# New start slots, engine owners and PSUM banks for all steps of a four-layer graph kernel

## The chip, the cores and the metric

The kernel runs on one Trainium2 chip, on 8 cores. Each core works on 4 of the 32 graphs and shares nothing with the others but the weights, which each core loads for itself. The metric is the device time of the slowest core, in microseconds. Before the change the median of 3 runs is 140.66 us (140.15 to 141.32).

## The reference

For each graph there are x (256 nodes by 256 features) and a symmetric 0/1 adjacency matrix adj. Four layers follow, each on a normalised and rectified input and each with a residual. Cut to what is computed:

```
h = relu(layernorm(x))
# layer 0: one weight per node, softmax over the nodes
q, k = split(h @ Wqk.T); v = h @ Wv.T
w = softmax(sum((q @ k.T / 8) * adj, -1), over nodes);   x = x + w * v
# layer 1: attention, 8 heads of 32, scores multiplied by 2*adj, not masked
q, k, v = h @ W.T + b
x = x + (softmax(q @ k.T * 32**-0.5 * (adj + adj)) @ v) @ Wo.T + bo
# layer 2: mean over neighbours
x = x + adj @ (h @ W + b) / sum(adj)
# layer 3: edge weights T = A*exp(leaky(sj + si + ab)) / row sum, 3 hops
H = h @ Wk[0] + (T h) @ Wk[1] + (T T h) @ Wk[2] + biases;   x = x + relu(H)
```

Everything is 32-bit. Precise products are made of a rounded part and a remainder: a step X_hi makes the rounded part, X_lo the remainder, and TensorE multiplies hi*hi, lo*hi and hi*lo.

## The kernel before

The work of each graph is cut into steps with names: stats, moments, rstd and norm make a layer norm (stats and moments always on VectorE, rstd always on GpSimd); turn0, turn1 and turn3 transpose the normalised x on TensorE; xt_hi (ScalarE) and xt_lo (VectorE) bring the transposed x out of PSUM in two parts; steps that end in _mm and _ml are matmuls, of the hi parts first and of the mixed products after them; adj_turn transposes adj; near_mm, w_own, w_all, w_max, w_exp, w_prob are the node weights of layer 0, x1 is its result; q1, k1, v1, scores, masked, neg, exp, heads_turn, pt, context, r_turn and c are the attention; x2, u2, x3, xw0 to xw2, alpha, y1, hid and x_out are what follows. Most steps occur once for each of graphs 0 to 3; masked, neg, exp, heads_turn and pt occur 8 times for each graph.

Three tables written by hand into the file say all that a planner would. DUE (line 28) gives each step of each graph a slot. steps_in_order (line 126) sorts all steps by slot, and each engine walks that one list, skipping the steps that aren't its own. So a slot is an order and no time at which anything happens: an engine issues its steps in the order of their slots, and each begins when the semaphores it waits for have come. A step that waits holds up everything behind it on its engine. OWNER (line 89) has one letter for each graph (for pt, one for each of 32 heads): V for VectorE, S for ScalarE, G for GpSimd. FIRST_BANK (line 99) gives each product its PSUM bank of 8, and uses_before (line 152) makes TensorE wait, ahead of a step, until the bank's last user has been read out by the step that FREED_BY names.

The engines' loops begin at lines 334 (SyncE, all loads and stores), 376 (GpSimd), 487 (ScalarE), 595 (VectorE) and 918 (TensorE). Ahead of its first four steps out of ON_TENSOR, TensorE makes IDLE = (21, 5, 2, 2) transposes of the identity (line 964) whose results nobody reads. The layer norm of layer 0 is norm0: VectorE at line 719, GpSimd at line 443. The later ones are at lines 725 (VectorE), 505 (ScalarE) and 449 (GpSimd), for example:

```
elif step == f"norm{n}":
    pool.wait_ge(*done(f"rstd{n}", g))
    for r in range(NT):
        last = nc.gpsimd.tensor_scalar(x_norm(g)[:, r, :], x_in(n, g)[:, r, :], mean_neg[:, g, n, r:r + 1],
                                       rstd[:, g, n, r:r + 1], ALU.add, ALU.mult)
```

Of the kernel before, what the change touches and what calls it, by code (L numbers as in the profile page):

```python
# [1141 lines left out]
```

How the kernel before makes its waits and increments, by code:

```python
        @block.sync  # L334
# [15 lines left out]
                    sp.dma_start(v0_in[:, g, :], w_v0[g * P:(g + 1) * P, :]).then_inc(s_v0[g], 16)  # L350
                if step == "load_w":
                    sp.dma_start(early[g], w_src[W_NAMES[g]].rearrange("(k p) n -> p k n", p=P)).then_inc(s_weights[g], 16)
                if step == "load_bqk":
                    for n, src in enumerate((b_q1, b_k1)):
                        sp.dma_start(bias_in[KT * n:KT * (n + 1), :], src.rearrange("(k p) -> k p", p=P))\
                            .then_inc(s_bias_in, 16)
                if step == "load_bv":
                    sp.dma_start(bv_row[:, :], row(b_v1)).then_inc(s_bv_in, 16)
                if step == "load_rows":
                    sp.wait_ge(s_weights[len(W_NAMES) - 1], 16)
                    for dst, src in ((o_row, b_o1), (b2_row, b2)):
                        sp.dma_start(dst[:, :], row(src)).then_inc(s_rows_in, 16)
                if step == "load_edge":
# [5 lines left out]
                    for n in range(HOPS):  # L369
                        sp.dma_start(edge_rows[:, 1 + n], b_k3[n:n + 1, :].broadcast_to([P, D])).then_inc(s_edge_in, 16)
                if step == "store":
                    sp.wait_ge(*done("x_out", g, h))
                    sp.dma_start(out[g, h * P:(h + 1) * P, :], x_even[:, g, h]).then_inc(s_stored, 16)
            sp.wait_ge(s_stored, 16 * 2 * G)
# [224 lines left out]
            def then(ins):  # L599
                made[0] += 1
                ins.then_inc(s_made, 1)
                dve.wait_ge(s_made, made[0])
```

## Time and profile before

| | |
|---|---|
| median of 3 runs | 140.66 us (140.15 to 141.32) |
| profiled execution, its own time | 140.84 us |
| span of its slowest core (5), first to last instruction | 139.0 us |
| spans of the 8 cores | 137.5 to 139.0 us |
| TensorE matmul busy | 128.6 us, 92% |
| VectorE busy | 118.0 us, 85% |
| ScalarE busy | 91.8 us, 66% |
| GpSimd busy | 72.0 us, 52% |
| DMA | 7.29 MB, 6.03 read and 1.05 written |

The span is the slowest core's; the profiled execution's own time is 1.84 us above it, which is what lies around the first and last instruction. In the rows further down, a timeline row has start, length, engine, line, operation, the names written and read and their shapes, the number of instructions, and in brackets the idle time of the engine before it and what ended it. A group row has the busy time and the mean in ns of one instruction behind the bar. Matmuls overlap, so that the length of one is more than the distance to the next. PE is TensorE, DVE VectorE, ACT ScalarE, POOL GpSimd.

### The profile page before, as it was taken

The numbers are of one execution on the slowest core, as the hardware profiler recorded it, in microseconds if no ns is written. First come the engines' busy times: TensorE is split into PE (matmuls) and PEld (weight loads), VectorE is DVE, ScalarE is ACT, GpSimd is POOL, SyncE is SP. The second block draws the span as 40 slices with busy tenths as digits, with TensorE's granted clock in tenths as the row PEclk, the third lists the DMA queues.
The fourth block names the chain that finished last, engine by engine and source line by source line (L and its number), as shares of the span: only waits on it lengthen the run. The fifth ranks groups of instructions, "written<-read, shape, count | busy, mean of one in ns | idle before, by whom it ended". The sixth has DMA issues, their size and how long they took to land.

```text
span 139.0 us, 3420 instructions; the slowest of 8 cores (137.5 to 139.0 us)
## 1 busy us (share of the span) xinstructions
PE 128.6 (92%) x1131; PEld 116.5 (84%) x1131; DVE 118.0 (85%) x409; ACT 91.8 (66%) x253; POOL 72.0 (52%) x150
## 2 busy tenths in 40 slices
...
GB/s 111 142 328 291 173 285 49 105 195 64 7 2 0 0 5 2 0 5 0 0 0 5 5 0 5 0 0 5 0 0 0 51 29 2 0 39 42 0 11 139
DMA packets 7672, 7.29 MB, mean 52 GB/s; under 512 B 740, under 2 KB 7528, under 8 KB 7656
## 3 DMA queue, kind: packets, MB, share of 16 engines
q1 hardware_dynamic: 7656, 7.08, 20.3%
...
HBM read 6.03 MB, written 1.05 MB: 51 GB/s over the span
## 4 chain that ended last, share of the span: by engine, by line
PE 79%; POOL 7%; DVE 6%; ACT 3%; issue 2%; DVEq 0%; POOLq 0%; ACTq 0%
PE work L937 44%; PE work L923 15%; PE work L1042 6%; PE work L1057 6%; PE work L964 3%; POOL spare L443 2%; POOL rstd L435 2%; PE work L1030 1%; PE work L1065 1%; DVE x_odd L637 1%; PE work L954 1%; POOL adj_hl L391 1%; ACT xt_hl L510 1%; ACT adj_t L514 1%; POOL spare L449 1%
## 5 line engine op out<-in xcount | busy, mean ns | idle before, releaser
L541 ACT ACTIVATE heads<-heads,s_neg 128x256 f32<-128x256 f32 x64 | 31.8, 503 | 4.4 <-POOL s_neg L422 4.3
L804 DVE CUSTOM_DVE_ANT_0 heads<-work,adj_n 128x256 f32<-128x256 f32 x64 | 23.4, 417 | 0.5 <-PE work L1042 0.4
L937 PE MATMUL work<-w_v,xt_hl 128*128 128x256 f32 (+2 forms) x108 | 19.2, 323 | 0.7 <-ACT xt_hl L510 0.6
L937 PE MATMUL work<-w_h,xt_hl 128*128 128x256 f32 (+1 forms) x144 | 19.4, 283 | 0.0
L937 PEld LDWEIGHTS work<-w_v,xt_hl 128*128 128x128 f32 x108 | 16.1, 200 | 2.1 <-issue 1.8
L923 PE MATMUL work<-ident,heads 128*128 128x128 f32 x128 | 17.9, 276 | 0.0
L937 PEld LDWEIGHTS work<-w_h,xt_hl 128*128 128x128 f32 x144 | 17.8, 189 | 0.0
L923 PEld LDWEIGHTS work<-ident,heads 128*128 128x128 f32 x128 | 14.2, 140 | 2.6 <-issue 2.5
L510 ACT ACTIVATE xt_hl<-work 128x512 fp32r<-128x512 f32 x12 | 7.0, 596 | 11.4 <-PE work L923 11.3
L937 PE MATMUL work<-left_hl,adj_hl 128*128 128x258 f32 (+1 forms) x96 | 13.7, 286 | 0.8 <-ACT left_hl L589 0.8
L551 ACT ACTIVATE heads<-work 128x512 f32<-128x512 f32 x25 | 14.1, 589 | 0.0
L422 POOL TENSOR_SCALAR s_neg<-s_top 128x2 f32<-128x2 f32 x32 | 6.2, 197 | 13.4 <-DVE s_top L804 13.0
L937 PEld LDWEIGHTS work<-left_hl,adj_hl 128*128 128x128 f32 x96 | 12.2, 189 | 0.9 <-DVE spare L637 0.9
L435 POOL TENSOR_TENSOR rstd<-var_eps,half 128x2 f32<-128x2 f32 x16 | 12.0, 748 | 1.3
L541 ACT ACTIVATION_READ_ACCUMULATOR heads<-heads,s_neg 128x1 f32 x64 | 12.4, 194 | 0.0
L730 DVE SCALAR_TENSOR_TENSOR xt_hl<-work,xt_hl 128x512 fp32r<-128x512 f32 x12 | 8.1, 681 | 3.0 <-ACT xt_hl L510 3.0
L1042 PE MATMUL work<-k_cols,q_cols 32*128 32x256 f32 x128 | 9.2, 399 | 1.0 <-ACT q_cols L534 0.8
L923 PE MATMUL work<-ident,spare 128*128 128x128 f32 x48 | 7.2, 275 | 2.2 <-POOL spare L443 1.7
L709 DVE BATCH_NORM_STATS2 stats<-x_odd 128x6 f32<-128x256 f32 x24 | 8.9, 414 | 0.1
L386 POOL TENSOR_TENSOR x_even<-x_odd,b_row 128x256 f32<-128x256 f32 x8 | 6.2, 793 | 4.8 <-DVE x_odd L849 4.8
L391 POOL TENSOR_TENSOR adj_hl<-spare,adj_hl 128x256 fp32r<-128x256 f32 x6 | 4.5, 775 | 7.3 <-DVE adj_hl L838 5.9
L1042 PEld LDWEIGHTS work<-k_cols,q_cols 32*128 32x128 f32 x128 | 5.9, 184 | 2.7 <-ACT q_cols L534 1.0
(144 smaller groups left out, 300.8 us busy)
## 6 DMA issues: line engine op xcount, KB each, us to landing
...
```

Of the source, the lines that this page charges most:

```text
L386: last = nc.gpsimd.tensor_tensor(dst[:, r, :], src[:, r, :], row[:, :], ALU.add)
L435: last = nc.gpsimd.tensor_tensor(rstd[:, g, n], var_eps[:, g, n], half[:, :], ALU.pow)
L510: nc.scalar.activation(flat(xt_hl[:, g, 0]), whole(f"turn{n}", g), ACT.Relu)\
L541: last = nc.scalar.activation(row_slot(g, h)[:, at], row_slot(g, h)[:, at], ACT.Exp, bias=s_neg[:, g, h, r:r + 1], accum_out=s_sum[:, g, r ...
L551: nc.scalar.activation(col_slot(g, h), whole("heads_turn", g, h), ACT.Copy).then_inc(signal(step, g, h), 1)
L709: last = nc.vector.bn_stats(stats[:, g, r], x_in(n, g)[:, r])
L730: nc.vector.scalar_tensor_tensor(out=flat(xt_hl[:, g, 1]), in0=whole(f"turn{n}", g), scalar=0.0, in1=flat(xt_hl[:, g, 0]).bitcast(F32), op ...
L804: last = nc.vector.tensor_tensor_reduce(row_slot(g, h)[:, r * N:(r + 1) * N], scores_ps(g, h)[:, r * N:(r + 1) * N], adj_n[:, g, r, :], SC ...
L923: last = nc.tensor.transpose(dst[:, k * 256 + r * P:k * 256 + (r + 1) * P], src(r, k), ident[:, :])
L937: last = nc.tensor.matmul(dst[:, r], lhs(p, k, r), rhs(q, k, r), start=begins, stop=ends)
L1042: last = nc.tensor.matmul(scores_ps(g, h * STRIPS + i)[:, r * N:(r + 1) * N], q_cols[at, g % 2, h, r * P:(r + 1) * P], k_cols[at, g % 2, h ...
L1057: last = nc.tensor.matmul(halves("context", g, N)[i * HD:(i + 1) * HD, h], v_rows[:, g, k, head * HD:(head + 1) * HD], col_slot(g, head)[: ...
```

## The change

No instruction's form is new and no function is touched. The three tables have new values: the slots of all steps (so each engine's order), the owners of 26 kinds of steps and the banks of all products. The loads have the same slots as before, so SyncE issues them in the same order; each store stands behind its x_out as before. Of the owners, norm0 goes from GVGV to VVVV, norm2 from GSGG to VSSS, x2_bias from GGGG to GVGV, r from VVVV to VSSS, alpha_lo from GGGV to VGVV; and VectorE copies 12 of the 32 turned heads (pt) out of PSUM instead of 7. The diff, cut to the slots that the prediction speaks of, the owners and some of the banks:

```diff
@@ DUE @@
-    "stats0_a": (301,), "moments0_a": (346,), "norm0_a": (365,), "stats0": (406, 946, 1157, 1535),
-    "moments0": (451, 1024, 1261, 1636), "norm0": (475, 1052, 1393, 1758), "rstd0": (529, 1204, 1299, 1686),
-    "turn0": (541, 1214, 1564, 1961), "qk_hi": (566,), "qk_lo": (598,), "xt0_hi": (605, 1283, 1628, 2030),
-    "v0_hi": (654, 706), "xt0_lo": (667, 1355, 1698, 2093), "qkp_mm": (674,), "v0_lo": (727, 752), "qkp_ml": (764,),
-    "adj_turn": (825, 1170, 1607, 1917), "qk0": (829, 1602, 2144, 2479), "v0_mm": (869, 1353, 1755, 2100),
-    "adj_t": (889, 1234, 1677, 1981), "adj_hi": (952, 1332, 1778, 2184), "v0_ml": (963, 1493, 2004, 2340),
-    "near_mm": (1010, 1655, 2240, 2543), "adj_lo": (1023, 1501, 1975, 2291), "w_own": (1224, 1824, 2386, 2699),
-    "bias_turn": (1257,), "split_hi": (1385, 1277, 1726, 1836, 2237, 2352, 2336, 2519),
-    "w_all": (1280, 1895, 2441, 2785), "bias_cols": (1311,), "w_max": (1322, 1939, 2590, 2860),
...
+    "stats0_a": (301,), "moments0_a": (346,), "norm0_a": (365,), "stats0": (446, 946, 1112, 1526),
+    "moments0": (491, 1024, 1213, 1652), "norm0": (510, 1052, 1240, 1702), "rstd0": (515, 1056, 1694, 1812),
+    "qk_hi": (566,), "turn0": (600, 1130, 1415, 1873), "qk_lo": (607,), "v0_hi": (621, 711),
+    "xt0_hi": (664, 1194, 1478, 2007), "v0_lo": (667, 772), "qkp_mm": (734,), "xt0_lo": (755, 1358, 1592, 2148),
+    "qkp_ml": (834,), "v0_mm": (879, 1274, 1550, 2195), "qk0": (899, 1549, 1897, 2454),
+    "v0_ml": (973, 1458, 1778, 2357), "adj_turn": (1020, 1735, 1691, 2016), "adj_t": (1084, 1803, 1852, 2080),
+    "near_mm": (1174, 1916, 2073, 2526), "adj_hi": (1178, 1901, 1954, 2182), "adj_lo": (1229, 2337, 2081, 2278),
+    "split_hi": (1356, 1246, 1686, 1863, 2129, 2332, 2671, 2504),
+    "split_lo": (1551, 1408, 1767, 1938, 2367, 2518, 2844, 2681), "w_own": (1418, 2088, 2207, 2765),
+    "w_all": (1529, 2173, 2336, 2909), "w_max": (1668, 2244, 2530, 2963), "w_exp": (1738, 2290, 2606, 3008),
+    "w_prob": (1827, 2427, 2701, 3091), "x1": (1931, 2563, 2869, 3196), "stats1": (2021, 2802, 2996, 3480),
+    "bias_turn": (2060,), "moments1": (2125, 2947, 3075, 3676), "bias_cols": (2141,),
+    "rstd1": (2224, 2987, 3107, 3829), "norm1": (2355, 3106, 3250, 3983), "turn1": (2474, 3225, 3914, 4176),
+    "xt1_hi": (2557, 3289, 4002, 4240), "k1_mm": (2626, 3548, 4082, 4758), "xt1_lo": (2642, 3547, 4098, 4441),
...
-    "turn1": (2500, 3120, 3867, 3910), "xt1_hi": (2572, 3184, 3931, 3980), "xt1_lo": (2639, 3248, 4107, 4047),
-    "k1_mm": (2643, 3329, 4048, 4893), "k1_ml": (2738, 3423, 4281, 5031), "k1": (2805, 3554, 4379, 5729),
-    "v1_mm": (2807, 3594, 6263, 5209), "v1_ml": (2901, 3776, 6357, 5464), "q1_mm": (2948, 3954, 4143, 4583),
-    "v1": (2969, 4166, 6425, 5544), "q1_ml": (3043, 4419, 4372, 4678), "q1": (3110, 4564, 4457, 5656),
-    "scores": (3205, 3470, 4726, 5511, 6008, 6586, 7278, 7631),
-    "masked": (3850, 3486, 3417, 3349, 3699, 3633, 4310, 3979, 5074, 4869, 4937, 5006, 5982, 5655, 5724, 5853, 6221,
...
+    "k1_ml": (2721, 3690, 4220, 5489), "q1_mm": (2768, 3453, 4405, 4311), "k1": (2788, 3756, 4294, 5695),
+    "q1_ml": (2862, 3780, 4500, 4940), "q1": (2930, 3879, 4567, 5451), "v1_mm": (2931, 3359, 6214, 5845),
+    "v1_ml": (3026, 3642, 6309, 5983), "scores": (3073, 3958, 4590, 5278, 5678, 6356, 6945, 7849),
+    "v1": (3135, 3709, 6389, 6091),
+    "masked": (3606, 3343, 3411, 3275, 4157, 4226, 4373, 4501, 4908, 4735, 5037, 5166, 5627, 5490, 5559, 5422, 5835,
...
-    "xw0_bias": (10128, 11101, 12094, 12582), "hid": (10295, 10255, 11649, 11688, 12680, 12720, 12943, 12903),
-    "x_out": (10368, 10334, 11821, 11788, 12854, 12820, 13016, 12982),
-    "store": (10373, 10339, 11826, 11793, 12859, 12825, 13021, 12987),
+    "y1_mm": (9994, 11263, 12246, 12436), "y1_ml": (10089, 11358, 12341, 12529),
+    "a_inv": (10156, 11425, 12408, 12597), "y1": (10194, 11526, 12495, 12635), "y1_hi": (10286, 11664, 12586, 12726),
+    "y1_lo": (10357, 11778, 12715, 12793), "hid_mm": (10372, 12057, 12660, 12842),
+    "hid_m1": (10608, 12175, 12818, 12936), "hid": (11738, 10682, 12195, 12235, 12854, 12894, 13040, 13000),
+    "x_out": (11914, 10787, 12369, 12335, 12933, 12967, 13113, 13080),
+    "store": (11919, 10792, 12374, 12340, 12938, 12972, 13118, 13085), "hid_m0": (11637, 12152, 12794, 12960),
@@ OWNER @@
-    "qk_hi": "V", "qk_lo": "V", "v0_hi": "SS", "v0_lo": "VG", "split_hi": "SVSSSVSS", "split_lo": "VVGGGGVG",
-    "adj_t": "SSSS", "adj_hi": "SSSS", "adj_lo": "GGGV", "norm0_a": "V", "norm0": "GVGV", "qk0": "VVSS",
-    "x1_bias": "GGGG", "norm1": "SGSV", "q1": "SSVS", "k1": "SVVS", "pt": "SVSSSVSSVVSSVSSSSSVVSSSSSSSSSSSS",
-    "s_wide": "GVVG", "r": "VVVV", "c_hi": "VSVV", "c_lo": "GGVV", "x2_bias": "GGGG", "norm2": "GSGG",
-    "norm3": "VSGS", "alpha": "VVVV", "alpha_hi": "SVVS", "alpha_lo": "GGGV", "xw1": "VSVS", "y1_hi": "SSVS",
-    "y1_lo": "VVVV", "xw0": "SSVS", "xw0_bias": "VGVG",
+    "qk_hi": "S", "qk_lo": "V", "v0_hi": "SV", "v0_lo": "GG", "split_hi": "SSSVSVSS", "split_lo": "GGVGVGGG",
+    "adj_t": "SSSS", "adj_hi": "VSSS", "adj_lo": "GGGV", "norm0": "VVVV", "qk0": "VSVS", "x1_bias": "GGGG",
+    "norm1": "SSGV", "q1": "SSSS", "k1": "SSVV", "pt": "SSSSVVSVVSSSSVSVVVSSSSVVSSSSVVSS", "s_wide": "GGGV",
+    "r": "VSSS", "c_hi": "SVVS", "c_lo": "GGVV", "x2_bias": "GVGV", "norm2": "VSSS", "norm3": "GGVV",
+    "alpha": "VVVV", "alpha_hi": "SSVS", "alpha_lo": "VGVV", "xw1": "VSSS", "y1_hi": "SSSS", "y1_lo": "GVVV",
+    "xw0": "SVSS", "xw0_bias": "GVGG", "norm0_a": "V",
@@ FIRST_BANK @@
-    "bias_turn": (6,), "adj_turn": (0, 4, 6, 6), "turn0": (0, 5, 7, 7), "qkp_mm": (1,), "v0_mm": (2, 0, 4, 2),
-    "turn1": (6, 6, 6, 0), "q1_mm": (7, 7, 4, 1), "k1_mm": (7, 5, 5, 7), "v1_mm": (6, 1, 6, 2),
-    "scores": (7, 0, 1, 4, 6, 4, 2, 3, 2, 3, 6, 5, 3, 6, 5, 4, 2, 6, 1, 5, 6, 1, 4, 5, 2, 7, 1, 0, 1, 4, 3, 7),
...
+    "bias_turn": (2,), "adj_turn": (4, 0, 1, 1), "turn0": (0, 5, 0, 0), "qkp_mm": (1,), "v0_mm": (2, 6, 4, 1),
+    "turn1": (3, 5, 7, 5), "q1_mm": (3, 4, 4, 6), "k1_mm": (0, 0, 4, 4), "v1_mm": (0, 2, 6, 4),
+    "scores": (3, 6, 7, 4, 3, 2, 0, 1, 5, 3, 2, 0, 5, 3, 2, 0, 6, 1, 3, 2, 5, 1, 0, 3, 7, 2, 3, 0, 1, 2, 5, 4),
...
```

## Rows read from the trace of the kernel before

**Rows 1.** Spans of the cores: microseconds, mean granted TensorE clock.

```profile
core 1: 138.5 us, clock 0.995
...
core 4: 138.0 us, clock 0.995
core 5: 139.0 us, clock 0.987
```

**Rows 2.** The page, busy time by engine: us, share of the span, instructions.

```profile
PE 128.6 (92%) x1131; PEld 116.5 (84%) x1131; DVE 118.0 (85%) x409; ACT 91.8 (66%) x253; POOL 72.0 (52%) x150
```

**Rows 3.** Stretches of cores 4 and 5, busy us of each engine, clock, DMA share, GB/s.

```profile
core 4: us, PE busy (x) PEld busy (x) DVE busy (x) ACT busy (x) POOL busy (x), PEclk, DMA share, GB/s
...
20.00:25.00 5.00, 4.87 (x33) 4.54 (x32) 4.71 (x19) 4.27 (x12) 5.00 (x8) 1.00 0.30 56
...
core 5: us, PE busy (x) PEld busy (x) DVE busy (x) ACT busy (x) POOL busy (x), PEclk, DMA share, GB/s
...
20.00:25.00 5.00, 4.88 (x25) 4.49 (x24) 3.24 (x16) 2.68 (x6) 4.85 (x9) 0.71 0.44 105
```

**Rows 4.** Stretches, core 5: the clock column of one microsecond.

```profile
20.00:21.00 1.00, 1.00 (x5) 1.00 (x5) 1.00 (x9) 1.00 (x3) 1.00 (x2) 0.50 0.99 325
```

**Rows 5.** Timeline of TensorE, core 5, the first 37 us.

```profile
4.60 1.53 PE L964 MATMUL work<-ident 128*128 128x128 f32 x7
...
14.00 2.32 PE L937 MATMUL work<-w_v,xt_hl 128*128 128x384 f32 x12 [0.32 <-ACT xt_hl L510]
18.05 0.66 PE L923 MATMUL work<-ident,spare 128*128 128x128 f32 x4 [1.73 <-POOL spare L443]
18.54 0.60 PE L923 MATMUL work<-ident,adj_n 128*128 128x128 f32 x4
18.98 1.35 PE L1030 MATMUL work<-qk,adj_t 128*128 128x65 f32 x8
20.09 2.91 PE L937 MATMUL work<-w_v,xt_hl 128*128 128x384 f32 x8
...
33.50 1.60 PE L937 MATMUL work<-xt_hl,w_q 128*128 128x256 f32 x12
...
36.28 1.15 PE L1042 MATMUL work<-k_cols,q_cols 32*128 32x256 f32 x16 [0.75 <-ACT q_cols L534]
```

**Rows 6.** Timeline of GpSimd, core 5.

```profile
8.13 0.96 POOL L414 TENSOR_TENSOR w_v<-heads,w_v 128x256 fp32r<-128x256 f32 x1 [0.91 <-ACT w_v L500]
...
14.84 3.16 POOL L443 TENSOR_SCALAR spare<-x_even,moments 128x256 f32<-128x256 f32 x2
```

**Rows 7.** Groups by line and shape, whole span.

```profile
L510 ACT ACTIVATE xt_hl<-work 128x512 fp32r<-128x512 f32 x12 | 7.0, 596 | 11.4 <-PE work L923 11.3
...
L505 ACT ACTIVATE spare<-x_odd,mean_rstd,rstd 128x256 f32<-128x256 f32 x10 | 5.5, 599 | 0.2
...
L815 DVE COPY heads<-work 128x512 f32<-128x512 f32 x7 | 4.7, 683 | 0.0
```

**Rows 8.** Timeline of VectorE, core 5.

```profile
10.55 0.62 DVE L719 TENSOR_SCALAR spare<-x_even,moments 128x256 f32<-128x256 f32 x2
...
12.85 0.39 DVE L655 CAST w_k<-heads 128x512 fp32r<-128x512 f32 x1
...
27.30 0.97 DVE L655 CAST w_h<-heads 128x512 fp32r<-128x512 f32 x1
...
41.86 1.18 DVE L725 TENSOR_SCALAR spare<-x_odd,moments,rstd 128x256 f32<-128x256 f32 x2
```

**Rows 9.** Timeline of TensorE, core 5, late stretch.

```profile
115.59 0.63 PE L923 MATMUL work<-ident,spare 128*128 128x128 f32 x4 [0.36 <-POOL spare L449]
...
130.79 2.08 PE L937 MATMUL work<-left_hl,adj_hl 128*128 128x258 f32 x16
133.63 1.66 PE L937 MATMUL work<-left_hl,adj_hl 128*128 128x256 f32 x12 [0.76 <-ACT left_hl L589]
```

**Rows 10.** Timeline of VectorE, core 5, the end.

```profile
135.96 0.75 DVE L915 SCALAR_TENSOR_TENSOR x_even<-spare,x_odd 128x256 f32<-128x256 f32 x2
```

More of the change, by code:

```diff
@@ L61 @@
-    "edge_weights": (4773,), "s_inv": (4787, 6289, 8024, 8933), "s_wide": (4820, 6374, 8107, 8970),
-    "r_turn": (5078, 6448, 8176, 9077), "r": (5143, 6554, 8283, 9157), "c": (5484, 6872, 8412, 9391),
-    "c_hi": (5605, 7298, 8483, 9462), "c_lo": (5657, 7369, 8529, 9587), "x2_mm": (5749, 7445, 8590, 9560),
[3 rows of a table removed]
-    "h_lo": (6675, 8628, 9330, 10506), "u2_ml": (6958, 8874, 9844, 10664), "u_hi": (7051, 8958, 9989, 10758),
[9 rows of a table removed]
-    "e_exp": (9194, 10705, 11781, 12083), "alpha": (9260, 10772, 11855, 12193),
@@ new lines @@
+    "split_lo": (1551, 1408, 1767, 1938, 2367, 2518, 2844, 2681), "w_own": (1418, 2088, 2207, 2765),
+    "w_all": (1529, 2173, 2336, 2909), "w_max": (1668, 2244, 2530, 2963), "w_exp": (1738, 2290, 2606, 3008),
+    "w_prob": (1827, 2427, 2701, 3091), "x1": (1931, 2563, 2869, 3196), "stats1": (2021, 2802, 2996, 3480),
+    "bias_turn": (2060,), "moments1": (2125, 2947, 3075, 3676), "bias_cols": (2141,),
[6 rows of a table added]
+    "masked": (3606, 3343, 3411, 3275, 4157, 4226, 4373, 4501, 4908, 4735, 5037, 5166, 5627, 5490, 5559, 5422, 5835,
+        6152, 6220, 6321, 6776, 6579, 6511, 6648, 7680, 7126, 7263, 7194, 8129, 8258, 8061, 8406),
@@ new lines @@
+    "neg": (3940, 3435, 3503, 3366, 4284, 4440, 4612, 4596, 5000, 4827, 5129, 5258, 5719, 5628, 5650, 5612, 5991,
+        6244, 6312, 6497, 6868, 6671, 6602, 6739, 7772, 7217, 7354, 7286, 8221, 8349, 8152, 8497),
+    "exp": (4051, 3488, 3586, 3389, 4307, 4463, 4641, 4739, 5023, 4850, 5152, 5300, 5833, 5734, 5931, 5635, 6030,
+        6275, 6374, 6521, 6914, 6767, 6668, 7111, 7803, 7508, 7410, 7311, 8289, 8387, 8175, 8535), "orow": (3675,),
+    "x1_bias": (4456, 4144, 3689, 4300),
+    "heads_turn": (4267, 3871, 3736, 3827, 4547, 4714, 4852, 4896, 5445, 4987, 5402, 6074, 6031, 5940, 6118, 5802,
+        6171, 6523, 6858, 6771, 7164, 6902, 6814, 7254, 7973, 7641, 7553, 7510, 8508, 8551, 8370, 8689),
@@ new lines @@
+    "edge_dots": (3806, 3900, 4569),
+    "pt": (4406, 4150, 3830, 3953, 4652, 4818, 4949, 4977, 6450, 5251, 5525, 6177, 6128, 6032, 6226, 5903, 7065,
+        6716, 7062, 6865, 7262, 7013, 6905, 7475, 8050, 7754, 7656, 7607, 8572, 8632, 8486, 8753),
+    "tail_rows": (3956,), "edge_shares": (4713,), "e_const": (4804,), "s_inv": (4878, 6289, 7392, 8692),
+    "edge_weights": (4894,), "s_wide": (4911, 6328, 7425, 8771), "r_turn": (5030, 6480, 7597, 9036),
+    "context": (5074, 5191, 6567, 6684, 7393, 7684, 8252, 8827), "r": (5106, 6619, 7705, 9099),
@@ L86 @@
+    "c": (5298, 6845, 7822, 9262), "c_hi": (5398, 6965, 7893, 9334), "c_lo": (5469, 7016, 7939, 9405),
[4 rows of a table added]
+    "u_hi": (7902, 8662, 9873, 10699), "u_lo": (8000, 8843, 9988, 10821), "x3_mm": (8111, 8733, 10136, 10795),
[10 rows of a table added]
+    "alpha_hi": (9785, 11002, 12020, 12347), "alpha_lo": (9904, 11074, 12065, 12435),
[4 rows of a table added]
+    "x_out": (11914, 10787, 12369, 12335, 12933, 12967, 13113, 13080),
+    "store": (11919, 10792, 12374, 12340, 12938, 12972, 13118, 13085), "hid_m0": (11637, 12152, 12794, 12960),
 }
 OWNER = {
-    "qk_hi": "V", "qk_lo": "V", "v0_hi": "SS", "v0_lo": "VG", "split_hi": "SVSSSVSS", "split_lo": "VVGGGGVG",
```

13 lines of the change are left out of this document (1 added, 12 removed), and 41 rows, old and new, of tables (DUE, FIRST_BANK).

## The prediction

> **What bounds the kernel now.** I read the spans of the cores first, then the page's busy times, the timeline of each engine over the first 37 us, the stretches of all cores there, and last the timelines of the end.
>
> TensorE is busy for 128.6 us of 139.0, VectorE for 118.0 [rows 2]. The order of TensorE's work doesn't change its sum, so the change can only move what TensorE waits, what its clock costs, and the last steps behind its last matmul. Such losses stand almost all in the first 37 us. The largest: turn0 of graph 2 starts at 18.05 after 1.73 us of idling, released by GpSimd's norm0 [rows 5], two instructions that took 3.16 us together [rows 6]. On VectorE the same step of graph 1 took 0.62 [rows 8]. The second loss follows it: the granted clock then falls to 0.50 [rows 4], the lower of its two levels, 1.2 GHz, after TensorE had idled and begun again. Eight matmuls take 2.91 us where twelve of the same shape took 2.32 before [rows 5]; at that pace eight are 1.55, so the clock costs about 1.36. This happens on core 5 but not on core 4: 25 matmuls against 33 in the same 5 us [rows 3]. It explains why core 5 is at 139.0 and core 4 at 138.0; core 1 reached 138.5 without it (its mean clock is 0.995) [rows 1]. So of the clock's 1.36 only 0.5 can be won on the slowest core. The third: 0.75 ahead of the first scores at 36.28 [rows 5]. After that two waits are left, 0.36 ahead of turn3 of graph 2 and 0.76 ahead of the last hid_mm [rows 9].
>
> **The change, part by part.** The loads keep their order and no DMA is moved against another; the stores follow their x_out. I go along the new order with durations of the trace; slots serve as order alone.
>
> (a) First 14 us. norm0 of graph 0 goes from GpSimd to VectorE and would be ready earlier, but TensorE is in its identity transposes until 6.13 [rows 5]: nothing is won. The second v0_hi copy moves to VectorE, ahead of xt0_lo, and waits there for its load; xt0_lo, qk0 and the layer norm of graph 1 are queued behind it, so qkp_ml waits, about 0.2 to 0.4. Both v0_lo are now GpSimd's, at 0.96 each [rows 6]; the second follows the VectorE copy and ends near 8.9, so v0_mm starts near 9.2. v0_mm and v0_ml now stand ahead of adj_turn; turn0 of graph 1 comes at about 11.4 with a gap of some 0.3, near_mm of graph 0 at 12.0, v0_mm of graph 1 at 12.8.
>
> (b) turn0 of graph 2. Ahead of its norm0 VectorE has stats (about 0.7) and the short adj_hi and moments, from 11.4 on; adj_hi waits for adj_t at 11.9. norm0 then starts near 12.8 and needs 0.62 [rows 8], which ends ahead of TensorE's v0_mm of graph 1 (12.8 plus 1.5). So turn0 starts at 14.3 instead of 18.05.
>
> (c) From there to the first scores. Six groups of transposes at 0.44 from start to start (18.54 to 18.98 [rows 5]) are 2.6; three near_mm at 1.1 (18.98 to 20.09) 3.3; the rest of v0 (a third of graph 1's twelve, all of graphs 2 and 3) 2.33 times 2.1 or 4.9; k1, q1 and v1 of graph 0 at 1.5 (twelve took 1.60 [rows 5] and overlap their neighbour) 4.5; four w_all and bias_turn at 0.2, 1.0. That is 16.3. With 0.6 of short waits (w_own, norm0 of graph 3, norm1 of graph 0 on ScalarE), the scores start at 14.3 + 16.3 + 0.6 = 31.2. Before, they start at 36.28: 5.1 earlier. But turn1 of graph 1 is no longer ahead of them (0.44), so 4.6 on core 5, and 3.3 on a core whose clock didn't fall.
>
> (d) What is late next. The new order has turn1 of graph 1 right behind the first scores, waiting for ScalarE's norm1 (two of 599 ns [rows 7]), and behind it v1_mm of graph 1, for which nothing stands between but ScalarE's xt1_hi (596 ns [rows 7]). I take 0.3 and 0.9 of idling: 1.2 lost, everything on TensorE's queue being behind it. Bounds: 0, if norm1 is early and the matmuls' overlap hides the copy, and 1.8, two norm instructions and a copy. Net of (a) to (d): 2.1 on cores like 1 and 4, 3.4 on core 5.
>
> (e) The middle and the end. By the counts of the owners and the durations of their steps in the trace VectorE gets about 1.8 us more, GpSimd 4 less, ScalarE 1.6 more; five more pt copies on VectorE are 5 times 0.683 [rows 7], three r fewer give back most of it. VectorE has 21 us of idle time in the span [rows 2], so I cost that at nothing; were the cover gone, it would be up to 1.8. The wait of 0.36 for a GpSimd norm [rows 9] goes, as norm3 of graph 2 is VectorE's; a wait of 0.8 for y1_hi, now of graph 2, stays, the last two y1 being side by side. At the end, from the last y1_ml on, VectorE has y1, two y1_lo, four hid and four x_out in a row, about 0.4 longer than the traced finish, in which two hid and two x_out lie ahead of the last matmuls ([rows 9, 10]: y1_ml, hid_mm of graph 3 at 133.63, last x_out from 135.96). Sum: 0, between 0.7 won and 0.9 lost.
>
> **One rule against the sum.** norm0 of graph 2 will now run beside GpSimd's adj_lo. The trace has such steps on VectorE in two sizes: a cast of 512 columns took 0.39 and 0.97, two norm instructions 0.62 and 1.18 [rows 8]. So an unlucky one costs 0.57; at 12.8 it still ends at 14.0, ahead of 14.3, hence 0 in the sum. The Trainium skill (SBUF — State Buffer, section "SBUF: two separate sides") says that VectorE in a two-port mode or with two SBUF inputs and GpSimd lock a shared port pair exclusively for a whole instruction, the loser being blocked. By that rule each of the two norm instructions could wait out a GpSimd instruction; the rows agree in that the longer sizes exist, and show smaller amounts than two whole waits.
>
> **The sum.** Slowest core: the larger of 138.5 - 2.1 = 136.4 and 139.0 - 3.4 = 135.6. The profiled execution lies 1.84 above its span (140.84 against 139.0): 138.2. The median of the runs is 0.18 below the profiled execution; I say 138.1.
>
> **The rivals.** (1) Collisions on the way: the lengthening of 0.57 hits not one hidden step but the VectorE queue again and again. The new order has about ten single-input SBUF steps on VectorE (norm0, norm2, norm3, adj_hi, split_hi). For it: two of four such rows are of the long size. Against it: most of these steps have slack. Four on the path are 2.3: 140.4; chance 0.16. The Trainium skill's section named above (SBUF — State Buffer, "SBUF: two separate sides") describes this very mechanism. (2) The clock falls all the same, from the new gap around turn1 of graph 1 or the one at 11 us. For it: it fell on a core after one gap of 1.73. Against it: the new gaps are 0.9 at most, and core 4 idled as long without it. Plus 1.36: 139.5; chance 0.10. (3) Slower: banks. VectorE frees the bank of 12 turned heads instead of 7, each behind masked steps in its in-order queue; if TensorE waits about 0.68, one copy, for each of the 12 in the attention, that is 8 us on the path, less the 2.1 won: 144. It decides against the change from 6 such waits on (4.1 less 2.1 is 2.0). Against it: with 7 such copies [rows 7] the trace has no TensorE wait over 0.3 between 37 and 100 us. Chance 0.07. (4) The change does nothing, because turn0 of graph 2 is not what holds the head: then 140.7; I give it 0.02, as the row names GpSimd's norm as the releaser.
>
> **How the numbers follow.** The forecast has 0.65. Its own range is 136.4 (no gaps in (d), 0.7 won in (e), 138.2 - 1.2 - 0.6) to 139.4 (0.6 more in (d), 0.9 lost in (e), rounded down as both together are unlikely). To hold 8 in 10 the range reaches to the first and second rival: 136.3 to 140.4. About 1% is what a measurement of this kernel can tell from no change, here 139.25 to 142.07. Faster by more: 0.64 of the forecast, 0.02 of the first rival, 0.04 of the second, 0.70. Slower by more: 0.07 of the banks and 0.01 of the first, 0.08. The rest, 0.22, is within 1%.
>
> **What would show it.** Right: turn0 of graph 2 starts near 14.3, the first scores near 31, the granted clock stays at 1.00 to the end on all cores, TensorE has a wait released by ScalarE's xt1_hi just before 34. Wrong: VectorE's norm0 rows over 1.2 on graph 2, turn0 of graph 2 after 15.5, TensorE waits with pt copies as releasers, or a middle part, from the first scores to the last x_out, over 101.5 us (before: 36.28 to 136.71, with turn1 of graph 1 outside it). The last would mean that I took the new middle as good as the old one with too little reason.

## The result, and the profile after

The changed kernel's median is 138.81 us (138.67 to 139.01, 4 runs), the kernel before beside it 140.99 over four runs. One of those four took 142.61 us in a slower state that any kernel falls into at times, and the ratio, which leaves such runs out, is 0.9871, 95% interval 0.984 to 0.9902. Run once more later the changed kernel gave 0.9822 [0.9748, 0.9895], from two runs. It is faster by 1.0 to 1.6%. Forecast were 138.1 us, in a range of 136.3 to 140.4. The spans of four of the eight cores, with the mean granted clock:

```profile
core 0: 136.4 us, clock 0.994
core 1: 135.0 us, clock 0.999
...
core 4: 136.8 us, clock 1.000
core 5: 136.3 us, clock 1.000
```

Against [rows 1] core 1 won 3.5 us, core 4 1.2 and core 5 2.7. The slowest core changed from 5 to 4, seven of the eight lie between 136.3 and 136.8, and no core has the lower clock in the head any more. The profiled execution took 138.67 us, 1.87 above its span. The page of the changed kernel, its busy line and the engines' and lines' shares of the chain that ended last:

```profile
PE 128.0 (94%) x1131; PEld 115.8 (85%) x1131; DVE 119.2 (87%) x413; ACT 94.8 (69%) x256; POOL 66.8 (49%) x141
...
PE 76%; POOL 10%; DVE 6%; ACT 4%; issue 2%; DVEq 0%; POOLq 0%
PE work L938 44%; PE work L924 14%; PE work L1058 6%; PE work L1043 6%; PE work L965 4%; POOL rstd L436 3%; POOL adj_hl L392 2%; PE work L1066 1%; ACT spare L506 1%; POOL w_k L392 1%; POOL w_q L392 1%; POOL w_o L392 1%; DVE spare L911 1%; ACT xt_hl L511 1%; PE work L955 1%
```

Lines stand one further down than before. TensorE has the same 1131 matmuls. VectorE has 1.2 us more work than in [rows 2] (counted were 1.8), ScalarE 3.0 more (1.6) and GpSimd 5.2 less (4). Yet GpSimd's share of the chain is 10%, where the page of the kernel before has 7%, and its lines have changed: no norm any more, but more of rstd and of adj_lo (adj_hl), and the low halves of the weights (w_k, w_q, w_o), nearly all of it in the head.

The timeline of TensorE, core 4, the counterpart of [rows 5] (start, us, engine, line, operation, idle before it and its releaser):

```profile
9.45 1.20 PE L938 MATMUL work<-w_v,xt_hl 128*128 128x256 f32 x8
...
11.62 0.60 PE L924 MATMUL work<-ident,spare 128*128 128x128 f32 x4
12.47 1.11 PE L1031 MATMUL work<-qk,adj_t 128*128 128x65 f32 x8 [0.25 <-ACT adj_t L515]
13.39 1.64 PE L938 MATMUL work<-w_v,xt_hl 128*128 128x384 f32 x8
14.86 0.60 PE L924 MATMUL work<-ident,spare 128*128 128x128 f32 x4
...
26.24 0.63 PE L924 MATMUL work<-ident,spare 128*128 128x128 f32 x4 [1.15 <-ACT spare L506]
...
32.43 1.15 PE L1043 MATMUL work<-k_cols,q_cols 32*128 32x256 f32 x16
33.83 0.63 PE L924 MATMUL work<-ident,spare 128*128 128x128 f32 x4 [0.25 <-ACT spare L506]
35.23 0.95 PE L938 MATMUL work<-w_v,xt_hl 128*128 128x256 f32 x6 [0.78 <-ACT xt_hl L511]
...
129.49 1.18 PE L938 MATMUL work<-left_hl,adj_hl 128*128 128x256 f32 x8 [0.65 <-ACT left_hl L590]
130.87 2.17 PE L938 MATMUL work<-left_hl,adj_hl 128*128 128x256 f32 x16 [0.20 <-DVE left_hl L902]
```

turn0 of graph 2 starts at 14.86 instead of 18.05 and without a wait. The first scores start at 32.43 instead of 36.28, 3.85 earlier. That sets a core beside another, whose clock had fallen. Core 4 itself, in the kernel before:

```profile
18.31 0.66 PE L923 MATMUL work<-ident,spare 128*128 128x128 f32 x4 [1.73 <-POOL spare L443]
...
35.23 1.15 PE L1042 MATMUL work<-k_cols,q_cols 32*128 32x256 f32 x16 [0.76 <-ACT q_cols L534]
```

So the same core won 3.45 up to turn0 of graph 2 and 2.80 up to the first scores; core 5 won 4.23 up to them (36.28 to 32.05). A new wait of 1.15 stands ahead of turn1 of graph 0, at 26.24. Its origin shows only when the chain is followed over three engines. ScalarE's norm1 begins at 25.01 and was idle for GpSimd:

```profile
25.01 1.09 ACT L506 ACTIVATE spare<-x_odd,mean_rstd,rstd 128x256 f32<-128x256 f32 x2 [0.84 <-POOL mean_rstd L439]
```

and GpSimd, on the same core 4, works without a pause from 12.96 until then:

```profile
12.96 1.48 POOL L392 TENSOR_TENSOR adj_hl<-adj_t,adj_hl 128x256 fp32r<-128x256 f32 x2 [0.89 <-DVE adj_hl L864]
14.40 1.48 POOL L392 TENSOR_TENSOR w_k<-heads,w_k 128x256 fp32r<-128x256 f32 x2
15.84 1.44 POOL L392 TENSOR_TENSOR w_q<-heads,w_q 128x256 fp32r<-128x256 f32 x2
17.36 0.24 POOL L435 TENSOR_SCALAR var_eps<-moments 128x2 f32<-128x2 f32 x1
17.68 1.44 POOL L436 TENSOR_TENSOR rstd<-var_eps,half 128x2 f32<-128x2 f32 x1
...
21.51 1.42 POOL L392 TENSOR_TENSOR adj_hl<-adj_t,adj_hl 128x256 fp32r<-128x256 f32 x2
...
23.42 1.10 POOL L436 TENSOR_TENSOR rstd<-var_eps,half 128x2 f32<-128x2 f32 x1
24.61 0.36 POOL L439 TENSOR_TENSOR mean_rstd<-mean_neg,rstd 128x2 f32<-128x2 f32 x1
```

The power on two columns takes 0.70 where nothing disturbs it. Here it took 1.44 and 1.10, and the moments it needed for graph 0's second norm were there at 21.98, while adj_lo of graph 2, whose reader (the aggregation) comes much later, was still ahead of it. On core 1 the same two powers took 0.69 each, norm1 began earlier, the wait is 0.21 (turn1 at 24.48), and the span is 135.0. Of the 1.8 us between the two cores 0.94 is this wait, which is 1.15 on the other seven cores; 0.82 was there before it (near_mm of graph 0 at 11.65 and 12.47).

### The profile page after: what moved, and what is told of

It reads as the page before. It is cut to its first block, busy times and chain, and to the rows that moved or that the text cites. A ratio compares the mean times of both kernels' runs of the same rounds, so it can differ in the third digit from the quotient of the medians.

```text
span 136.8 us, 3415 instructions; the slowest of 8 cores (135.0 to 136.8 us)
## 1 busy us (share of the span) xinstructions
PE 128.0 (94%) x1131; PEld 115.8 (85%) x1131; DVE 119.2 (87%) x413; ACT 94.8 (69%) x256; POOL 66.8 (49%) x141
## 4 chain that ended last, share of the span: by engine, by line
PE 76%; POOL 10%; DVE 6%; ACT 4%; issue 2%; DVEq 0%; POOLq 0%
PE work L938 44%; PE work L924 14%; PE work L1058 6%; PE work L1043 6%; PE work L965 4%; POOL rstd L436 3%; POOL adj_hl L392 2%; PE work L1066 1%; ACT spare L506 1%; POOL w_k L392 1%; POOL w_q L392 1%; POOL w_o L392 1%; DVE spare L911 1%; ACT xt_hl L511 1%; PE work L955 1%
## 5 line engine op out<-in xcount | busy, mean ns | idle before, releaser
L938 PE MATMUL work<-w_v,xt_hl 128*128 128x256 f32 (+2 forms) x108 | 18.2, 309 | 0.8 <-ACT xt_hl L511 0.8
L423 POOL TENSOR_SCALAR s_neg<-s_top 128x2 f32<-128x2 f32 x32 | 7.0, 221 | 20.9 <-DVE s_top L805 20.8
L938 PEld LDWEIGHTS work<-w_v,xt_hl 128*128 128x128 f32 x108 | 15.0, 189 | 1.2 <-DVE x_odd L638 1.0
L436 POOL TENSOR_TENSOR rstd<-var_eps,half 128x2 f32<-128x2 f32 x16 | 12.7, 793 | 1.3
L552 ACT ACTIVATE heads<-work 128x512 f32<-128x512 f32 x20 | 11.4, 588 | 0.3 <-PE work L924 0.3
L387 POOL TENSOR_TENSOR v_rows<-v_rows,bk_row 128x256 f32<-128x256 f32 x6 | 4.3, 735 | 11.2 <-ACT v_rows L594 11.2
L924 PE MATMUL work<-ident,spare 128*128 128x128 f32 x48 | 7.8, 289 | 1.4 <-ACT spare L506 1.4
L1058 PE MATMUL work<-heads,v_rows 128*32 128x256 f32 x128 | 8.2, 384 | 0.0
L816 DVE COPY heads<-work 128x512 f32<-128x512 f32 x12 | 8.1, 684 | 0.0
```

The lines of the kernel that those rows point to most:

```text
L436: last = nc.gpsimd.tensor_tensor(rstd[:, g, n], var_eps[:, g, n], half[:, :], ALU.pow)
L552: nc.scalar.activation(col_slot(g, h), whole("heads_turn", g, h), ACT.Copy).then_inc(signal(step, g, h), 1)
L816: nc.vector.tensor_copy(col_slot(g, h), whole("heads_turn", g, h)).then_inc(signal(step, g, h), 1)
L924: last = nc.tensor.transpose(dst[:, k * 256 + r * P:k * 256 + (r + 1) * P], src(r, k), ident[:, :])
L938: last = nc.tensor.matmul(dst[:, r], lhs(p, k, r), rhs(q, k, r), start=begins, stop=ends)
L1058: last = nc.tensor.matmul(halves("context", g, N)[i * HD:(i + 1) * HD, h], v_rows[:, g, k, head * HD:(head + 1) * HD], col_slot(g, head)[: ...
```

## The experiments

**One owner alone, in the old order.** My theory was that GpSimd's norm0 held the head.

```diff
 (kernel before)
-"norm0": "GVGV"
+"norm0": "GVVV"
```

> The kernel before with one owner changed: norm0 of graph 2 goes from GpSimd to VectorE. Theory (the head's wait for this one GpSimd step, and the clock that falls after it, are most of the gain): turn0 of graph 2 starts near 16.3 instead of 18.05, no core's clock falls in the head, 1.7 us less on cores like 4 and 3.0 on core 5; time 139.0, ratio 0.987. Rival (the whole new order is needed, as other steps hold the head too): the next wait takes the place of this one, at most 0.6 us less, ratio 0.996 or more.

Measured: 141.33 us (10 runs), ratio 1.0014 [0.9977, 1.005]. The theory fell. The wait of 1.73 is gone, turn0 of graph 2 comes 1.9 us sooner behind v0_mm of graph 1 (2.16 on core 2, 4.05 on core 5 of the kernel before), and then near_mm of graph 1 waits, 1.43 on every core. Timeline of TensorE, core 2, of this kernel:

```profile
16.88 0.60 PE L923 MATMUL work<-ident,spare 128*128 128x128 f32 x4
...
19.35 1.08 PE L1030 MATMUL work<-qk,adj_t 128*128 128x65 f32 x8 [1.43 <-DVE qk L740]
```

It waits for VectorE's qk0 of graph 1, because VectorE now has the norm ahead of it, and longer instructions. Timeline of VectorE, same core:

```profile
15.38 1.09 DVE L719 TENSOR_SCALAR spare<-x_even,moments 128x256 f32<-128x256 f32 x2
16.39 1.22 DVE L659 TENSOR_TENSOR w_k<-heads,w_k 128x512 fp32r<-128x512 f32 x1
17.54 0.68 DVE L659 TENSOR_TENSOR w_q<-heads,w_q 128x512 fp32r<-128x512 f32 x1
...
18.80 0.40 DVE L740 TENSOR_TENSOR qk<-work,rstd 128x256 f32<-128x256 f32 x1
```

The new cost is in the first two rows: the norm at 1.09 where it has taken 0.62, w_k at 1.22 where the same instruction right behind it takes 0.68. And on five of the eight cores the granted clock then fell for 3.41 us, near 20 to 21 us. The stretches of core 2 (start and end, length, busy us of PE, PEld, DVE, ACT, POOL, granted clock, DMA share, GB/s):

```profile
20.00:21.00 1.00, 1.00 (x8) 1.00 (x8) 1.00 (x3) 0.16 (x1) 1.00 (x2) 1.00 0.53 178
21.00:22.00 1.00, 1.00 (x6) 1.00 (x5) 1.00 (x8) 0.00 (x0) 1.00 (x3) 0.51 0.03 10
```

Of the three cores without the fall two are at 136.9 and one at 137.6, those with it at 138.8 to 139.4. Part of that distance is not the clock's: core 2 starts v0_mm of graph 1 at 14.72, core 0 at 13.64.

**The gap filled.** To part the wait from the clock, one kernel fills TensorE's gap of the old kernel with work that nobody reads, and one does so for the kernel with the one owner changed.

```diff
 (kernel before; ahead of turn0 of graph 2, in its own bank)
+for _ in range(8):
+    nc.tensor.transpose(whole(step, g)[:, 0:P], ident[:, :], ident[:, :])
```

> The kernel before with 8 transposes of the identity in TensorE's wait ahead of turn0 of graph 2, into that step's own bank, so that the wait of 1.73 us is filled. Theory (the fall of the clock comes from that idling): no core shows a granted clock of 0.50 between 17 and 26 us; the slowest core is 1.36 less than core 5 was and at most 0.5 less than the slowest of the others: 140.3, ratio 0.995 to 0.998, and a smaller spread of the runs. Rival (the fall has another cause): the same share of cores falls, ratio 1.00.

Measured: 140.44, ratio 0.996 [0.9923, 0.9998], as expected. TensorE waits 0.86 instead of 1.73, no core's clock falls in the head, spans 137.5 to 138.7 against 139.0 for core 5 [rows 1]. The rest of the wait stays, and so does most of the time.

```diff
 (kernel before, norm0 "GVVV"; in adj_turn, graph 2, in its own bank)
+for _ in range(8):
+    nc.tensor.transpose(whole(step, g)[:, 0:P], ident[:, :], ident[:, :])
```

> The kernel before with norm0 of graph 2 on VectorE as in e1_one_norm, and eight transposes of the identity in adj_turn of graph 2's own bank ahead of it (they were 1.03 us long in e7_fill_gap), so that TensorE stands still for about 0.4 us instead of 1.43 before near_mm of graph 1. Theory (e1_one_norm's gain of 1.2 us was there on every core and was taken back by the lower granted clock on the cores that show it): no core falls to 0.50 for 3.41 us near 20 us, all cores take 136.9 to 137.6 us, ratio 0.984 to 0.990. Rival (what took the gain back is VectorE's later queue, and the clock only goes with it): ratio 0.997 to 1.003 again, with waits later in the head on every core.

Measured: 139.87, ratio 0.9923 [0.9888, 0.9958]. The wait before near_mm is 0.56 and no core falls. Six cores take 137.1 to 137.8, core 4 138.4, core 5 139.4 (that one is 2.0 us behind core 0 already at v0_mm of graph 1; it waited 0.83 at 7.13). The centre lies just outside the 0.990 that the theory allowed, and outside the rival's 0.997 to 1.003. Against the old kernel, in which the clock falls on two cores, this is 0.8%; against e7_fill_gap, where it is as steady as here, 0.4%, and those two intervals overlap. The traces tell the two apart better. From the start of v0_mm of graph 1 to that of the first scores, in us:

| kernel | cores whose clock stayed | cores whose clock fell |
|---|---|---|
| before | 20.95 to 20.98 (6 cores) | 22.28, 22.30 |
| before, filled (e7_fill_gap) | 20.95 to 20.98 (8) | |
| one owner (e1_one_norm) | 20.35 to 20.39 (3) | 21.85 to 22.04 (5) |
| one owner, filled (e10_one_norm_filled) | 20.35 to 20.52 (8) | |

With the clock steady the one owner is worth 0.6 us in the old order; a fall of the clock costs 1.3 to 1.7, and with it on five cores instead of two nothing was left of the 0.6.

**The two tables apart.**

```diff
 (kernel before)                         (kernel after)
-OWNER of before                         -OWNER of after
+OWNER of after                          +OWNER of before
```

> Slots and banks of the kernel before with all new owners. Theory: norm0 of graph 2 on VectorE takes the wait of 1.73 away as in the one-owner run, but the owners were chosen for another order, so later waits come (GpSimd and ScalarE get steps in places where they are late): between 138.7 and 140.3, ratio 0.986 to 0.997. Rival (the order carries the gain, not the owners): ratio 1.00 or more.

> Slots and banks of the changed kernel with the owners of before. Theory: norm0 of graph 2 (GpSimd, over 2.2 us for two instructions, behind adj_lo) holds turn0 of graph 2 at 16 or later, and every other of its GpSimd steps is later too, so the wait ahead of turn1 of graph 0 grows over the 1.15 us of the changed kernel: 141 to 143, ratio 1.00 to 1.015. Rival (the order carries the gain): ratio 0.99.

Measured: the old order and banks with the new owners 146.95, ratio 1.0412 [1.0317, 1.0506]; the new order and banks with the old owners 154.96, ratio 1.0944 [1.0831, 1.1058]. Both lie far outside what I and the rivals had expected. The owners alone don't carry the gain, nor do order and banks, which were not parted from each other; each is a loss without the other. Timeline of TensorE of the second kernel, core 0:

```profile
17.28 0.63 PE L924 MATMUL work<-ident,spare 128*128 128x128 f32 x4 [2.06 <-POOL spare L444]
...
37.28 0.63 PE L924 MATMUL work<-ident,spare 128*128 128x128 f32 x4 [1.01 <-POOL spare L450]
40.35 1.67 PE L938 MATMUL work<-w_v,xt_hl 128*128 128x256 f32 x8 [2.44 <-ACT xt_hl L511]
```

The first two are released by norms that the old table has on GpSimd and the new on VectorE and ScalarE. Around the third the granted clock fell as well, on all eight cores, between 39 and 42 us. In the first kernel the waits are smaller, and those that the kernel before doesn't have lie mostly from 60 us on (0.47, 1.01, 0.60, 0.92 on core 0), the first two released by pt copies on VectorE, the last by GpSimd.

**The one owner taken back, in the new order.**

```diff
 (kernel after)
-"norm0": "VVVV"
+"norm0": "VVGV"
```

> The changed kernel with norm0 of graph 2 given back to GpSimd, one owner. Theory: GpSimd needs 2.3 to 3.2 us for it in front of adj_lo, split_lo and all rstd of the head, which have no idle time between them from 13 to 25 us, so both turn0 of graph 2 (about 1.5 us later) and turn1 of graph 0 (2.3 or more later) wait: time 141.1 to 142.5, ratio 1.00 to 1.01. Rival (VectorE pays for the norm what GpSimd saves, as it took 1.52 us there): within 0.5 us of the changed kernel, ratio 0.985 to 0.99.

Measured: 140.86 (10 runs), ratio 0.9974 [0.9935, 1.0013], by the medians 2.0 us slower than the changed kernel, by the ratios 1.0%. Timeline of TensorE, core 4:

```profile
16.37 0.63 PE L924 MATMUL work<-ident,spare 128*128 128x128 f32 x4 [1.76 <-POOL spare L444]
27.77 0.41 PE L924 MATMUL work<-ident,spare 128*128 128x128 f32 x2 [1.15 <-ACT spare L506]
```

The wait ahead of turn0 of graph 2 is back and reaches the end in full; that of turn1 did not grow, though I had said it would. From v0_mm of graph 1 to the first scores all eight cores take 21.0 us, where seven of the changed kernel take 19.0. The same letter that is worth 0.6 us in the old order, and those only with a steady clock, is worth 2.0 in the new one, most of the gain. And after 1.76 of idling no clock fell in the head on any core.

**The new wait: its cause, and where it goes.** Two kernels take adj_lo out of the way of GpSimd's rstd1 of graph 0. The first moves only graph 2's, by one place.

```diff
 (kernel after)
-"adj_lo": (1229, 2337, 2081, 2278)
+"adj_lo": (1229, 2337, 2338, 2278)
```

> The changed kernel with one slot moved: GpSimd makes adj_lo of graph 2 (first read at u2, 75 us later) behind rstd1 of graph 0 and adj_lo of graph 1. Theory (GpSimd's queue without a pause from 13 to 25 us sets turn1 of graph 0): rstd1 of graph 0 starts at about 22.0, when its moments are there, instead of 22.9; the wait of 1.15 falls to 0.1 to 0.4 and all that follows comes 0.8 to 1.0 earlier: 137.9, ratio 0.980 to 0.983. Rival (VectorE's and ScalarE's chain to norm1 is as late as GpSimd's): under 0.3 us less, ratio that of the changed kernel.

Measured: 140.04, ratio 0.9918 [0.9886, 0.995]: no gain, rather a loss. Timelines of TensorE and then of GpSimd, core 4:

```profile
24.93 0.63 PE L924 MATMUL work<-ident,spare 128*128 128x128 f32 x4 [0.22 <-ACT spare L506]
33.87 0.63 PE L924 MATMUL work<-ident,spare 128*128 128x128 f32 x4 [1.49 <-ACT spare L506]
```

```profile
23.62 3.44 POOL L392 TENSOR_TENSOR adj_hl<-adj_t,adj_hl 128x256 fp32r<-128x256 f32 x4
27.01 4.12 POOL L392 TENSOR_TENSOR w_h<-heads,w_h 128x256 fp32r<-128x256 f32 x6
31.10 0.19 POOL L434 TENSOR_SCALAR mean_neg<-moments 128x2 f32<-128x2 f32 x1
```

The first wait is gone and turn1 of graph 0 starts 1.3 us earlier. The queue of GpSimd is as long as before, though, and graph 1's rstd1 begins where it did (31.06 in the changed kernel): what was won at 26 us is waited for at 33.87. On two cores the granted clock fell there as well (35.07 and 36.84). On the other six the way to the first scores is 18.2 us on each, 0.8 less than on seven cores of the changed kernel, and from there to the last x_out it is 102.9 to 103.0, 0.9 more. So adj_lo had to leave the stretch, and not only change its place in it.

```diff
 (kernel after)
-"adj_lo": (1229, 2337, 2081, 2278)
+"adj_lo": (6000, 7800, 7801, 2278)
```

> The changed kernel with the three adj_lo of GpSimd (graphs 0, 1, 2) taken out of the head, to slots 6000, 7800 and 7801, ahead of their u2. Theory: VectorE's norm0 of graph 2 falls from 1.52 to about 0.62 us, as nothing of GpSimd runs beside it; the wait ahead of turn1 of graph 0 is gone; 1.1 to 1.3 us less than the changed kernel, 137.6, ratio 0.976 to 0.981. Rival: the three steps of 1.4 us hold neg steps of the attention, which exp and TensorE wait for, and the gain is given back there: ratio 0.985 or more.

Measured: 138.35 (137.73 to 139.09, 4 runs), ratio 0.9771 [0.9711, 0.9831], which is the ratio expected; the time is 0.75 above the 137.6 expected. It is the best kernel of this study, though its interval overlaps that of the changed kernel's second measurement. The traces are clearer: seven cores take 135.5 to 136.0 us, norm0 of graph 2 takes 0.62 again, and six cores need 18.2 us from v0_mm of graph 1 to the first scores instead of 19.0. Timeline of TensorE, core 5:

```profile
24.86 0.63 PE L924 MATMUL work<-ident,spare 128*128 128x128 f32 x4 [0.21 <-ACT spare L506]
31.16 1.15 PE L1043 MATMUL work<-k_cols,q_cols 32*128 32x256 f32 x16
33.69 1.19 PE L938 MATMUL work<-w_v,xt_hl 128*128 128x256 f32 x8 [0.78 <-ACT xt_hl L511]
```

The first scores start at 31.16. It takes two things to make the wait of 1.15. Core 1 of the changed kernel has the same queue without a pause, but its powers were short; core 1 of this kernel has a power of 1.36, but 1.51 us of idle time on GpSimd ahead of rstd1. Both wait 0.21. Core 0 was slowest, at 137.2, for another reason; its timeline of VectorE, and then of TensorE:

```profile
39.66 0.43 DVE L616 CUSTOM_DVE_ANT_0 v_rows<-w_v,a_w 128x256 f32<-128x256 f32 x1 [1.81 <-DMA edge_rows<-in_L_gnn_bk]
...
42.63 1.12 DVE L726 TENSOR_SCALAR spare<-x_odd,moments,rstd 128x256 f32<-128x256 f32 x2
```

```profile
43.90 0.63 PE L924 MATMUL work<-ident,spare 128*128 128x128 f32 x4 [1.85 <-DVE spare L726]
```

edge_dots waits for the last load, and norm1 of graph 3 is queued behind it on VectorE. In the new order edge_dots stands at slot 3806, in the old at 4227.

**The changed kernel again.**

> The changed kernel itself, beside the two that follow, to have them on one chip. All theories: ratio 0.984 to 0.990, turn1 of graph 0 waits about 1.15 us on most cores.

Measured: ratio 0.9822 [0.9748, 0.9895]. In its profiled execution core 4 took 140.0 us, and the reason is the same wait of edge_dots for its load (2.73, landed at 41.6) and of TensorE behind it (2.76 at 45.84), with the granted clock at 0.50 from 45.48 for 3.41 us. So the changed kernel has it too, in some executions.

**edge_dots moved back.** Three kernels put it behind norm1 of graph 3.

```diff
 (e8: the kernel with adj_lo late; e9: kernel after; e11: as e8)
-"edge_dots": (3806, 3900, 4569)
+"edge_dots": (4290, 4450, 4569)   # e8 and e9
+"edge_dots": (4310, 4510, 4569)   # e11, behind k1 of graph 2
```

> The changed kernel with two edits of slots: adj_lo of graphs 0 to 2 late in GpSimd's queue, as in e6_lo_late, and edge_dots on VectorE at 4290 and 4450 (before 3806 and 3900), behind norm1, xt1_lo and the first adjacency products of graph 3. In e6_lo_late seven cores took 135.5 to 136.0 us and core 0 took 137.2, where edge_dots waited 1.81 for the last edge_rows transfer with norm1 of graph 3 queued behind it. Theory (VectorE's queue behind that transfer makes the slowest core): turn1 of graph 3 waits under 0.5 us on every core, whenever the transfer lands; slowest span near 136.0, ratio 0.968 to 0.975, and its interval narrower than before. Rival (the transfers of the late core delay the rest of it too, or the four edge steps are late for v1 of graph 3, which waits for them): the slowest core stays at 137 and above, ratio 0.976 to 0.982.

> The changed kernel with edge_dots alone moved to slots 4290 and 4450; adj_lo stays where the change put it. Theory: the typical core keeps its 136.7 us, since in the profiled execution of the changed kernel none stood on the edge_rows transfer; only executions in which the transfer lands near 40 us gain, so the median stays within 0.4 us of the changed kernel and the ratio is 0.982 to 0.988. Rival (the products of the first scores are held by edge_dots in every execution): the typical core gains 0.5 us or more, ratio 0.980 or lower; or the moved steps are late for graph 1's products, ratio 0.990 or more.

Measured: 0.9871 [0.9834, 0.9909] and 0.9924 [0.9895, 0.9952]. By the ratios the first lost 1.0% against the kernel without this edit (by the medians 0.9 us), the second 0.5% against the changed kernel (1.2 us); both theories fell. On the first, turn1 of graph 3 waits on no core, as meant, and every core takes 61.4 to 61.5 us between the first scores and the last r_turn, where the kernel without the edit takes 60.2: 1.2 lost in exchange. TensorE, core 3:

```profile
45.78 1.70 PE L938 MATMUL work<-xt_hl,w_q 128*128 128x256 f32 x12 [0.66 <-DVE k_cols L782]
51.38 0.63 PE L924 MATMUL work<-ident,heads 128*128 128x128 f32 x4 [0.36 <-ACT heads L542]
```

The first row blamed k1 of graph 2, which VectorE had right behind edge_dots, so the last kernel exchanges the two.

> As e8_lo_and_dots_late, with edge_dots at 4310 and 4510 instead of 4290 and 4450, so that they stand behind VectorE's k1 of graph 2 (slot 4294), which in e8_lo_and_dots_late ran 1.46 us behind the products ahead of it and released TensorE 0.66 us late at 45.78. Theory (in e8_lo_and_dots_late the place ahead of k1, not the late edge steps as such, cost 0.66 at 45.78 and the 0.36 at 51.38 that followed from it): neither wait is there, the slowest core's span is near 136.0 us with no core at 137, ratio 0.966 to 0.975. Rival (the edge steps are in the way of the products of the scores wherever they stand in this stretch, and their old place was a gap): a wait of 0.3 us or more at an exp or a score stays, spans 136.5 and above, ratio 0.978 to 0.987.

Measured: 139.49, ratio 0.987 [0.9815, 0.9925]; the rival held. TensorE, core 3:

```profile
47.43 1.15 PE L1043 MATMUL work<-k_cols,q_cols 32*128 32x256 f32 x16 [0.52 <-ACT q_cols L535]
50.92 0.66 PE L924 MATMUL work<-ident,heads 128*128 128x128 f32 x4 [0.24 <-DVE s_top L805]
52.41 0.63 PE L924 MATMUL work<-ident,heads 128*128 128x128 f32 x4 [0.35 <-ACT heads L542]
```

The wait for k1 is gone, and three others (0.52, 0.24, 0.35) stand in its place. The four products of parts 0 and 1 are 2.4 us of VectorE's queue (0.65, 0.95 and twice 0.41 in the first of these kernels); where the change put them there is room for that, and 40 to 52 us, where the products of the scores begin, has none. The early place costs nothing where the load has landed when VectorE comes to it, near 38 us, and cost 1.85 and 2.76 on the two cores where it hadn't (landings at 39.6 and 41.6). Whether an earlier load would take that away was not tried.

## Why the prediction was right, and where not

The time lies in the range, and what was forecast happened: without norm0 on GpSimd turn0 of graph 2 no longer waits, and the head is shorter. The sum was 0.7 us too hopeful, and two of my own signs of being wrong came: norm0 of graph 2 took over 1.2, and the middle over 101.5. By its steps, on core 4:

(a) First 14 us: "v0_mm starts near 9.2", turn0 of graph 1 at 11.4, near_mm at 12.0, v0_mm of graph 1 at 12.8. Traced: 9.45, 11.62, 12.47, 13.39. That is 0.25, 0.22, 0.47 and 0.59 late, a mis-sized term. It is also about as large as the spread of the cores, which I had not counted: v0_mm of graph 1 starts between 12.56 (core 1) and 13.39.

(b) turn0 of graph 2 at 14.3: it came at 14.86, without a wait, 0.56 late, and the whole of that comes from (a). norm0 was itself mis-sized. VectorE, core 4, the counterpart of [rows 8]:

```profile
13.07 1.52 DVE L720 TENSOR_SCALAR spare<-x_even,moments 128x256 f32<-128x256 f32 x2
```

I had allowed 1.19 for an unlucky one, with an end at 14.0; it took 1.52 beside GpSimd's adj_lo and ended at 14.59. It stayed hidden because v0_mm of graph 1 was late as well. Had TensorE been ready at the forecast 14.3, this row would have cost 0.3. The Trainium skill (SBUF — State Buffer, section "SBUF: two separate sides") has the loser of the port pair stand still for a whole instruction of the other, where VectorE runs in a two-port mode or with two SBUF inputs. The excess here is 0.90, one GpSimd instruction of 0.74 and part of a second: by that rule the row is no surprise; my bound, taken from the single pair of 1.18 in [rows 8], was too small.

(c) From there to the scores: 16.3 + 0.6 forecast, 17.57 traced. The 16.3 of TensorE work held (17.57 less the wait of 1.15 is 16.42). The waits were mis-sized, 1.15 for 0.6. I had named norm1 of graph 0 on ScalarE as one of them and did not follow it back to GpSimd's queue. I had counted GpSimd's load over the whole span, where it falls, and not over the stretch from 13 to 25 us, where the new order gives it no pause. This is the step that missed: with (a) it is 1.1 of the 1.23 between 31.2 and 32.43. With adj_lo late core 5 had the first scores at 31.16, 16.74 behind its turn0 of graph 2 at 14.42; there the sum of (c), 16.9, is what a core does.

(d) Behind the scores: 0.3 + 0.9 forecast, 0.25 + 0.78 traced, with the releasers named.

(e) Middle and end: 0. From the first scores to the last x_out (its two instructions end at 134.52) it is 102.09, before 100.43. The 1.66 more are turn1 of graph 1 (0.44) and the waits of (d) (1.03), which leaves 0.2. The wait of 0.36 ahead of turn3 went, and 0.65 and 0.20 ahead of the hid_mm stand where 0.76 stood [rows 9]. So 0 was right, while the mark of 101.5 that I set as refuting it was wrong by my own numbers: 100.4 + 0.44 + 1.2 is already 102.1.

The sum. From 139.0 to 136.8 are 3.85 won to the scores less 1.66 behind them, 2.2; forecast were 5.1 less 1.64. By cores I had 2.1 for those whose clock hadn't fallen and 3.4 for core 5; measured 1.2 on core 4, 2.7 on core 5, and 3.5 on core 1, which waits only 0.21 at turn1 and from which I worked out the slowest core. That core 1 would then be the fastest I did not see. So the forecast span of 136.4 lies closer to the measured 136.8 than its steps deserve, and that is luck: for core 4 the same steps give 138.0 less 2.1, which is 135.9 and 0.9 too little, and for core 1 they give 1.4 too much. Another 0.3 of the 0.7 is the last step: I put the median 0.18 below the profiled execution, and it came out 0.14 above.

The rivals. (1) Collisions again and again: this is what the miss consists of, on GpSimd's side rather than VectorE's. rstd took 1.44 and 1.10 for 0.70, which is 1.14 on the queue that ended the wait of 1.15. The rival's price of 2.3 was not reached. (2) The clock: it fell on no core of the changed kernel in the head; in after_again it did on one, near 45 us. (3) Banks: no TensorE wait is released by a pt copy, with 12 copies of 684 ns on VectorE; in the old order the same owners do give such waits. Its price was added up wrongly: 144 takes the 2.1 off twice, and 138.1 plus 8 is 146. (4) fell, as the kernel is faster. But my reason for the forecast, that GpSimd's norm0 holds the head, is half of the truth: e1_one_norm shows that while VectorE's old queue behind it stays, moving it wins 0.6 us at a steady clock and nothing in the median.
